# Expert weights laid out by rows of every expert, one spread of routing weights a stage, and another order of norm and projections

## The chip, the cores and the metric

The kernel runs on the 8 cores of one Trainium2 chip, as one program on each. Four sequences of 512 tokens are computed; two cores share a sequence and nothing is exchanged between cores. The metric is the device time of the slowest core in microseconds (us).

## The reference, cut to what matters

Two layers, each an attention and a mixture of experts, with residuals and layer norms. The change is about the two expert parts:

```python
# layer 0: 8 experts, F = 256, weights [E, D, F], [E, F, D], D = 256, 512 tokens a core
weights = golden_weights(x, Wr, temperature)          # [token, 8]
# layer 1: 16 experts of 176 rows, top 4, and shared experts of 352 rows, 256 tokens a core
h = silu(einsum('td,edh->teh', xf, w1)) * einsum('td,edh->teh', xf, w3)
y = einsum('teh,ehd,te->td', h, w2, cw)                # routed, scaled by cw
z = silu(xf @ sw1) * (xf @ sw3) @ sw2                  # shared, not scaled
return y + z
```

Ahead of each stands `(x - mean) / sqrt(var + eps)` over the 256 features. All experts are computed for all tokens, and the hidden values are multiplied by the routing weight, which is zero for experts that are not chosen.

## The kernel before

x stands in SBUF as tiles of 128 tokens. Every product of float32 values is made of three fp32r matmuls (`mm3`, its lines 71 to 73): each operand is split in a rounded high part and a low rest.

The expert part is `experts`, run with 4 tiles (512 tokens) in layer 0 and 2 tiles (256 tokens) in layer 1. The hidden rows are cut in chunks of 128: 16 chunks in layer 0 (two chunks an expert), 25 in layer 1 (22 of routed rows, of which most hold rows of one or two experts, then 2.75 of shared rows). For a chunk c:

- its weights (gate, up and down, 384 KB) come by DMA from the SP queue into a ring slot; ScalarE rounds them (`high`, L158) and POOL makes the low part (`low`, L164). The ring has 8 slots, and 17 in layer 1; a slot is loaded again after `used` of its last chunk.
- PE makes the gate and up products (`up(c)`: 12 matmuls over all tokens); ScalarE applies Silu (L663); VectorE multiplies (`gated(c)`, L732).
- PE spreads the routing weights over the chunk's 128 rows (`spread(c)`, L800): a bf16 matmul of a selector matrix `sel[:, c]` with the turned weights `wT`, into bank 6 or 7 of PSUM. In layer 0 two chunks share one spread (8 in all), in layer 1 each chunk has its own (25). A spread from the third on waits until the bank's last reader is done (`scaled`).
- VectorE multiplies (h, L763), ScalarE rounds h (`h_hi`, L681), VectorE makes the rest (`low(c)`: `h_lo`, L756), and PE makes `down(c)`: 12 matmuls of 256 columns in layer 0, 6 in layer 1, which accumulate over all chunks in banks 0 and 1.

The gate and up products run `ahead` chunks (4 in layer 0, 8 in layer 1) before the down products. At the stage's start the routing (`golden_route`, `top_route`) runs on VectorE while PE makes the first products; it ends with the three bf16 parts of the weights (`wx`, last part L750), which PE turns (L855), ScalarE copies (`wT`, L676), and the first spread uses. POOL waits for `wx` (`routed`) and goes on with the low parts of the next chunks, and in layer 0 with the weights of the second attention, before it comes to chunk 8.

The order on each engine is written out by hand, and waits are semaphores. Ahead of layer 0's experts the first attention ends with two halves of its output projection (`projected(0)`, `projected(1)`, which need `y_lo` of their half, L428); VectorE adds each to x (`added`, L455). The norm runs in the same two halves f (HT = 2 tiles each): `moments(f)` (L693, L697, L700), ScalarE's Ln and Exp, then `normalised(f)`, which is three small steps (L705 to L707) and the normalisation (L709); PE transposes (L817), ScalarE and VectorE split, PE makes the router's products (L823). While PE waits it runs `keep_clock`, matmuls that nothing reads (L80). In layer 1 a half is one tile (HT = 1).

## Time and profile before

| | us |
|---|---|
| median of 3 runs | 255.83 (255.67 to 256.22) |
| the profiled execution | 256.54 |
| its span on the slowest core | 254.2 |
| spans of the other cores | 251.9 to 254.2 |
| busy: PE, VectorE, ScalarE, POOL | 234.5, 180.7, 127.2, 123.6 |

The span counts from the first to the last instruction of a core. Starts in the timeline are from the span's start. A matmul's own duration contains the way through the array; what it costs a busy PE is the distance to the next start. A row's bracket says how long the engine was idle before it and what ended that.

### The profile page before, as it was taken

To read this page: it belongs to the slowest core of one execution; us is meant where nothing else is said; L and a number is where in the kernel's file an instruction comes from. 1 tells how busy PE (TensorE), PEld (TensorE's weight loads), DVE (VectorE), ACT (ScalarE), POOL (GpSimd) and SP (SyncE) were. 2 spreads that over 40 slices of the span, in tenths; PEclk is the share of its full clock that TensorE was granted. 3 is DMA by queue.
4 is the path that set the end of the run, shared out by engine and by line. 5 is a ranking of instruction groups with operands and counts; after the bars stand their busy time and mean duration, and the time that the engine had idled before them with its cause. 6 is when DMAs were issued, how large, how long until landed. Compare 5 with 4: busy or idle time off the path is not lost.

```text
span 254.2 us, 4692 instructions; the slowest of 8 cores (251.9 to 254.2 us)
## 1 busy us (share of the span) xinstructions
PE 234.5 (92%) x1686; PEld 186.5 (73%) x1686; DVE 180.7 (71%) x443; ACT 127.2 (50%) x251; POOL 123.6 (49%) x137
## 2 busy tenths in 40 slices
PE   7598998799999999999899999989979989999994
PEld 2577865487787888889378545655738979999993
DVE  2879777667895758555868787882576989965472
ACT  2479963252435344437151357857425466666341
POOL 7318860202998444449600368205514079998200
PEclk9799999999999999999999999999999999999999
DMA  6999400970033241427600000000049405660001
GB/s 143 285 319 295 159 3 0 274 233 3 0 86 102 63 124 64 125 62 170 204 0 0 3 0 1 4 0 4 0 140 259 160 1 143 177 163 19 3 0 41
DMA packets 10166, 24.35 MB, mean 96 GB/s; under 512 B 1824, under 2 KB 3360, under 8 KB 10016
## 3 DMA queue, kind: packets, MB, share of 16 engines
q1 hardware_dynamic: 10144, 24.07, 32.5%
q8 instruction: 13, 0.21, 0.3%
q14 instruction: 9, 0.07, 0.1%
HBM read 23.80 MB, written 0.26 MB: 95 GB/s over the span
## 4 chain that ended last, share of the span: by engine, by line
PE 62%; DVE 20%; POOL 7%; ACT 5%; issue 3%; DMA 2%; SPq 0%; DVEq 0%; ACTq 0%
PE psum L71 14%; PE psum L72 13%; PE psum L73 13%; PE psum L80 3%; PE psum L1423 3%; POOL ring_lo L164 2%; PE psum L1461 2%; PE psum L1447 2%; DMA x<-in_x 2%; DVE psum L1272 2%; PE psum L527 2%; PE psum L800 2%; POOL l_w_lo L117 2%; DVE x_gat L732 1%; PE psum L1450 1%
## 5 line engine op out<-in xcount | busy, mean ns | idle before, releaser
L164 POOL TENSOR_TENSOR ring_lo<-ring_raw,ring_hi 128x128 fp32r<-128x128 f32 (+2 forms) x96 | 88.0, 950 | 59.7 <-ACT ring_hi L158 26.5
L71 PE MATMUL psum<-x_xT_hi,ring_hi 128*128 128x256 f32 (+1 forms) x166 | 56.8, 342 | 0.4 <-POOL ring_lo L164 0.4
L72 PE MATMUL psum<-x_xT_lo,ring_hi 128*128 128x256 f32 (+1 forms) x166 | 53.5, 323 | 0.0
L73 PE MATMUL psum<-x_xT_hi,ring_lo 128*128 128x256 f32 (+1 forms) x166 | 53.5, 322 | 0.0
L756 DVE TENSOR_TENSOR x_h_lo<-x_h,x_h_hi 128x256 fp32r<-128x256 f32 (+1 forms) x41 | 42.1, 1027 | 1.6 <-ACT x_h_hi L681 1.6
L663 ACT ACTIVATE x_sil<-psum 128x256 f32<-128x256 f32 (+1 forms) x41 | 18.9, 466 | 44.6 <-PE psum L73 44.5
L732 DVE TENSOR_TENSOR x_gat<-psum,x_sil 128x256 f32<-128x256 f32 (+1 forms) x41 | 21.5, 525 | 24.0 <-PE psum L73 23.3
L158 ACT ACTIVATE ring_hi<-ring_raw 128x768 fp32r<-128x768 f32 x41 | 33.6, 838 | 5.0 <-DMA ring_raw<-in_f 5.0
L71 PEld LDWEIGHTS psum<-x_xT_hi,ring_hi 128*128 128x128 f32 x166 | 31.5, 190 | 3.2 <-POOL ring_lo L164 0.7
L73 PEld LDWEIGHTS psum<-x_xT_hi,ring_lo 128*128 128x128 f32 x166 | 31.2, 188 | 2.8
L72 PEld LDWEIGHTS psum<-x_xT_lo,ring_hi 128*128 128x128 f32 x166 | 31.4, 189 | 2.3
L71 PE MATMUL psum<-ring_hi,x_h_hi 128*128 128x256 f32 x114 | 32.7, 287 | 0.0
L72 PE MATMUL psum<-ring_lo,x_h_hi 128*128 128x256 f32 x114 | 31.9, 279 | 0.0
L73 PE MATMUL psum<-ring_hi,x_h_lo 128*128 128x256 f32 x114 | 31.7, 278 | 0.0
L681 ACT ACTIVATE x_h_hi<-x_h 128x256 fp32r<-128x256 f32 (+1 forms) x41 | 20.3, 496 | 8.1 <-DVE x_h L763 4.7
L763 DVE TENSOR_TENSOR x_h<-psum,x_gat 128x256 f32<-128x256 f32 (+1 forms) x41 | 21.3, 519 | 3.2 <-PE psum L800 3.0
L80 PE MATMUL psum<-conb 128*128 128x512 bf16 (+1 forms) x85 | 21.6, 380 | 1.0 <-DVE x L775 0.8
L71 PEld LDWEIGHTS psum<-ring_hi,x_h_hi 128*128 128x128 f32 x114 | 21.5, 189 | 0.7 <-DVE x_h_lo L756 0.2
L72 PEld LDWEIGHTS psum<-ring_lo,x_h_hi 128*128 128x128 f32 x114 | 21.5, 188 | 0.5
L73 PEld LDWEIGHTS psum<-ring_hi,x_h_lo 128*128 128x128 f32 x114 | 21.4, 188 | 0.0
L1272 DVE CUSTOM_DVE_ANT_0 psum<-psum,conb 128x512 f32<-128x512 f32 (+1 forms) x32 | 17.3, 579 | 2.4 <-PE psum L1423 2.3
L1142 ACT ACTIVATE a_prob<-psum 128x512 f32<-128x512 f32 x24 | 14.2, 597 | 8.0 <-PE psum L1450 7.9
(307 smaller groups left out, 413.7 us busy)
## 6 DMA issues: line engine op xcount, KB each, us to landing
ring_raw<-in_f SPq DMA_DIRECT2D x41, 384.0 KB, 4.7
l_rope<-in_rope SPq DMA_DIRECT2D x1, 1092.5 KB, 10.7
e_sel<-in_sel SPq DMA_DIRECT2D x1, 800.0 KB, 12.8
l_w_raw<-in_w SPq DMA_DIRECT2D x1, 768.0 KB, 5.5
con<-in_con SPq DMA_DIRECT2D x1, 528.5 KB, 7.7
x<-in_x SPq DMA_DIRECT2D x2, 256.0 KB, 4.2
a_w_raw<-in_w SPq DMA_DIRECT2D x1, 512.0 KB, 7.5
e_sel<-in_sel SPq DMA_DIRECT2D x1, 512.0 KB, 8.4
```

The costliest lines, as they stand in the source:

```text
L71: pe.matmul(out, w_hi, x_hi, start=first, stop=False, skip_group_check=True)
L72: pe.matmul(out, w_hi, x_lo, start=False, stop=False, skip_group_check=True)
L73: return pe.matmul(out, w_lo, x_hi, start=False, stop=last, skip_group_check=True)
L80: pe.matmul(unread, left, right, start=True, stop=True, skip_group_check=True)
L158: act.activation(self.of(c).hi[:, :], self.of(c).raw[:, :], ACT.Copy).then_inc(self.s["high"], 1)
L164: last = pool.tensor_tensor(self.of(c).lo[:, part], self.of(c).raw[:, part], self.of(c).hi[:, part].bitcast(f32), ALU.subtract)
L663: act.activation(sil[c % DEEP][:, :], gate_at(c), ACT.Silu).then_inc(s["silu"], 1)
L681: act.activation(h_hi[c % HB][:, :], h[c % HB][:, :], ACT.Copy).then_inc(s["h_hi"], 1)
L732: dve.tensor_tensor(gat[c % NG][:, :], up_at(c), sil[c % DEEP][:, :], ALU.mult).then_inc(s["gated"], 1)
L756: dve.tensor_tensor(h_lo[c % HB][:, :], h[c % HB][:, :], h_hi[c % HB][:, :].bitcast(f32), ALU.subtract).then_inc(s["h_lo"], 1)
L763: dve.tensor_tensor(h[c % HB][:, :], bank(6 + spread_of[c] % 2)[:, 0:n], gat[c % NG][:, :], ALU.mult).then_inc(s["scaled"], 1)
L1272: last = dve.tensor_tensor_reduce(score, score, later, 1.0, -BIG, ALU.add, ALU.max, mx[:, slot, h:h + 1])
```

## The change

- The rows of the experts are laid out on the host so that each chunk of 128 holds 16 rows of each of the 8 experts (layer 0), or 8 rows of each of the 16 (layer 1; its 2816 routed rows fill 22 chunks). Row p of every routed chunk then belongs to the same expert, so one selector of 128 x 128 and one spread serve the stage. Its result stays in bank 6.
- The selectors' DMAs shrink from 512 and 800 KB to 32 KB each.
- Shared chunks (the last 3 of layer 1) are no longer multiplied by one: ScalarE and VectorE read the gated product itself.
- `roots` is split off `normalised`. In layer 0 the order on VectorE is roots(0), second addition, moments(1), normalised(0), roots(1), normalised(1); in layer 1 it is as before. Of the six filler matmuls ahead of the second half's transposes one stays in layer 0.
- The first attention's first addition stands ahead of `rest(1)`.
- In layer 1 the gate product of chunk 8 is made before the wait for `wx`, and its up product before the first spread.

```diff
--- before.py
+++ after.py
@@ -445,8 +445,8 @@
         gated(1)
         rest(0)
         scaled(1)
+        added(dve, 0)
         rest(1)
-        added(dve, 0)
 
     def added(dve, f):
 
@@ -621,12 +621,8 @@
     at_fold = C_FOLD0 if n_exp == E0 else C_FOLD1
     fold = con[0:2 * n_exp, at_fold:at_fold + n_exp]
     logits = bank(6)[:, 0:tiles * n_exp]
-    spread_of = {}
-    spreads = []
-    for c in range(chunks):
-        if not (n_exp == E0 and c % (F0 // P)):
-            spreads.append(c)
-        spread_of[c] = len(spreads) - 1
+    routed_chunks = n_exp * (F0 if n_exp == E0 else F1) // P
+    weights = bank(6)[:, 0:n]
 
     def gpsimd(pool):
         pool.wait_ge(small_in, small_dmas)
@@ -643,6 +639,9 @@
     turned = lambda f: bank(2 + f)[:, 0:KC * HT * P].rearrange("p (k t) -> p k t", k=KC)
 
     spare = (conb[:, M_ID:M_ID + P], conb[:, M_Q:M_Q + T])
+    by_half = HT > 1
+
+    h_of = lambda c: h[c % HB] if c < routed_chunks else gat[c % NG]
 
     def scalar(act):
         for f in range(2):
@@ -675,10 +674,13 @@
         act.wait_ge(s["wT_psum"], 1)
         act.activation(wT[:, :], bank(7)[0:WR, :].bitcast(bf16)[:, 0:n], ACT.Copy).then_inc(s["wT"], 1)
         for c in range(chunks):
-            act.wait_ge(s["scaled"], c + 1)
+            if c < routed_chunks:
+                act.wait_ge(s["scaled"], c + 1)
+            else:
+                act.wait_ge(s["gated"], c + 1)
             if c >= HB:
                 act.wait_ge(stream.s["used"], first_chunk + c - HB + 1)
-            act.activation(h_hi[c % HB][:, :], h[c % HB][:, :], ACT.Copy).then_inc(s["h_hi"], 1)
+            act.activation(h_hi[c % HB][:, :], h_of(c)[:, :], ACT.Copy).then_inc(s["h_hi"], 1)
             if c in rounded:
                 stream.high(act, first_chunk + rounded[c])
             if c + ahead < chunks:
@@ -699,12 +701,14 @@
             dve.wait_ge(s["moments"], f + 1)
             dve.tensor_scalar(ve[:, tiles_of(f)], mv[:, tiles_of(f), 1], EPS, None, ALU.add).then_inc(s["var_eps"], 1)
 
-        def normalised(f):
+        def roots(f):
             of_half = tiles_of(f)
             dve.wait_ge(s["rstd0"], f + 1)
             step(dve.scalar_tensor_tensor(n1[:, of_half], r0[:, of_half], -0.5, r0[:, of_half], ALU.mult, ALU.mult))
             step(dve.tensor_tensor(n2[:, of_half], n1[:, of_half], ve[:, of_half], ALU.mult))
             step(dve.scalar_tensor_tensor(rstd[:, of_half], n2[:, of_half], 1.5, r0[:, of_half], ALU.add, ALU.mult))
+
+        def normalised(f):
             for i in range(f * HT, (f + 1) * HT):
                 last = dve.tensor_scalar(xhat[:, i, :], x[:, i, :], mv[:, i, 0:1], rstd[:, i:i + 1], ALU.subtract, ALU.mult)
             last.then_inc(s["xhat"], 1)
@@ -714,15 +718,21 @@
             dve.tensor_tensor(xT_lo[:, :, of(f)], turned(f), xT_hi[:, :, of(f)].bitcast(f32), ALU.subtract).then_inc(s["xT_lo"], 1)
 
         moments(0)
-        add_second(dve, 1)
+        if by_half:
+            roots(0)
+            add_second(dve, 1)
+            moments(1)
+        else:
+            add_second(dve, 1)
+            roots(0)
         normalised(0)
-        moments(1)
+        if not by_half:
+            moments(1)
+        roots(1)
         normalised(1)
         rest(0)
         rest(1)
         step(dve.memset(wx[:, :, 3 * n_exp:], 0.0))
-        if n_exp == E1:
-            step(dve.memset(wx[:, :, 3 * E1:3 * E1 + 1], 1.0))
 
         def gated(c):
             dve.wait_ge(s["up_psum"], c + 1)
@@ -753,14 +763,15 @@
 
         def low(c):
             dve.wait_ge(s["h_hi"], c + 1)
-            dve.tensor_tensor(h_lo[c % HB][:, :], h[c % HB][:, :], h_hi[c % HB][:, :].bitcast(f32), ALU.subtract).then_inc(s["h_lo"], 1)
-
+            dve.tensor_tensor(h_lo[c % HB][:, :], h_of(c)[:, :], h_hi[c % HB][:, :].bitcast(f32), ALU.subtract).then_inc(s["h_lo"], 1)
+
+        dve.wait_ge(s["spread_psum"], 1)
         for c in range(chunks):
-            dve.wait_ge(s["gated"], c + 1)
-            dve.wait_ge(s["spread_psum"], spread_of[c] + 1)
-            if c >= HB:
-                dve.wait_ge(s["h_lo"], c - HB + 1)
-            dve.tensor_tensor(h[c % HB][:, :], bank(6 + spread_of[c] % 2)[:, 0:n], gat[c % NG][:, :], ALU.mult).then_inc(s["scaled"], 1)
+            if c < routed_chunks:
+                dve.wait_ge(s["gated"], c + 1)
+                if c >= HB:
+                    dve.wait_ge(s["h_lo"], c - HB + 1)
+                dve.tensor_tensor(h[c % HB][:, :], weights, gat[c % NG][:, :], ALU.mult).then_inc(s["scaled"], 1)
             if c >= 1:
                 low(c - 1)
             if c + ahead - 1 < chunks:
@@ -792,13 +803,6 @@
             product(c, "gate_psum", tt, done)
             product(c, "up_psum", tt, done)
 
-        def spread(c):
-            if c in spreads:
-                m = spread_of[c]
-                if m >= 2:
-                    pe.wait_ge(s["scaled"], spreads[m - 1])
-                pe.matmul(bank(6 + m % 2)[:, 0:n], sel[:, c * P:(c + 1) * P], wT[:, :], start=True, stop=True).then_inc(s["spread_psum"], 1)
-
         def down(c):
             slot = stream.of(first_chunk + c)
             pe.wait_ge(s["h_lo"], c + 1)
@@ -831,12 +835,14 @@
                 last = pe.matmul(logits[:, i * n_exp:(i + 1) * n_exp], lgT[:, i * P:(i + 1) * P], fold, start=(i == 0), stop=True, skip_group_check=True)
             last.then_inc(s["logits"], 1)
 
-        by_half = HT > 1
         pe.wait_ge(small_in, small_dmas)
         for f in range(2):
             for step in ("stats", "var_eps", "rstd0"):
                 pe.wait_ge(s[step], f + 1)
-                keep_clock(pe, bank(5), *spare)
+                if f == 0 or not by_half:
+                    keep_clock(pe, bank(5), *spare)
+            if f == 1 and by_half:
+                keep_clock(pe, bank(5), *spare, 1)
             transposed(f)
         pe.wait_ge(s["r_lo"], 1)
         pe.wait_ge(s["xT_lo"], 1)
@@ -850,18 +856,18 @@
         product(0, "up_psum")
         for c in range(1, ahead):
             up(c)
+        if not by_half:
+            product(ahead, "gate_psum")
         pe.wait_ge(s["wx"], 1)
         for i in range(tiles):
             last = pe.transpose(bank(7)[0:WR, :].bitcast(bf16)[:, i * P:(i + 1) * P], wx[:, i, :], conb[:, M_ID:M_ID + P])
         last.then_inc(s["wT_psum"], 1)
-        product(ahead, "gate_psum")
+        product(ahead, "gate_psum" if by_half else "up_psum")
         pe.wait_ge(s["wT"], 1)
-        spread(0)
-        spread(1)
-        product(ahead, "up_psum")
+        pe.matmul(weights, sel[:, :], wT[:, :], start=True, stop=True).then_inc(s["spread_psum"], 1)
+        if by_half:
+            product(ahead, "up_psum")
         for c in range(chunks):
-            if c + 2 < chunks:
-                spread(c + 2)
             if 1 <= c < chunks - ahead:
                 up(c + ahead)
             if c >= 1:
@@ -1615,7 +1621,7 @@
         for tag, chunks, n_exp in (("e0", CH0, E0), ("e1", CH1, E1)):
             router = sb(f"{tag}_router_raw", [P, KC, n_exp]), sb(f"{tag}_router", [P, KC, 2, n_exp], f32r)
             side = sb(f"{tag}_side", [P, E1 + E0 * E0 + E1 * E1 + G1 * G1])
-            sel = sb(f"{tag}_sel", [WR, chunks * P], bf16)
+            sel = sb(f"{tag}_sel", [WR, P], bf16)
             small.append((router, side, sel, sems(nc, lasting, tag, "small_in")["small_in"], 80 if n_exp == E0 else 64))
         with ExitStack() as place:
             a0 = sems(nc, first, "a0", A0_SEMS)
@@ -1649,7 +1655,7 @@
             else:
                 sp.dma_start(side[:, 0:E1], dram["ebias"].broadcast_to([P, E1])).then_inc(came, 16)
             sp.dma_start(side[:, E1:], dram["tie"]).then_inc(came, 16)
-            sp.dma_start(sel[:, :], dram[f"sel{layer}"].rearrange("r c p -> r (c p)").bitcast(bf16)).then_inc(came, 16)
+            sp.dma_start(sel[:, :], dram[f"sel{layer}"].bitcast(bf16)).then_inc(came, 16)
 
         with nc.Block() as block:
             @block.sync
@@ -1767,17 +1773,10 @@
                                 stack[HALF * (HPT * t + hh) + e, at + 32 * hh + 8 * c + e] = 1.0
     conb = np.zeros((P, M_N), np.float32)
     conb[:, M_ID:M_ID + P] = np.eye(P)
-    sel0 = np.zeros((WR, CH0, P), np.float32)
-    sel1 = np.zeros((WR, CH1, P), np.float32)
-    for sel, nch, e_n, f in ((sel0, CH0, E0, F0), (sel1, CH1, E1, F1)):
-        for c in range(nch):
-            for j in range(P):
-                e = (c * P + j) // f
-                if e < e_n:
-                    for part in range(3):
-                        sel[part * e_n + e, c, j] = 1.0
-                elif e_n == E1 and c * P + j < E1 * F1 + SH1:
-                    sel[3 * E1, c, j] = 1.0
+    sel0, sel1 = np.zeros((WR, P), np.float32), np.zeros((WR, P), np.float32)
+    for sel, e_n in ((sel0, E0), (sel1, E1)):
+        for part in range(3):
+            sel[part * e_n + p // (P // e_n), p] = 1.0
     tie = np.zeros((P, E0 * E0 + E1 * E1 + G1 * G1), np.float32)
     at = 0
     for n in (E0, E1, G1):
@@ -1824,12 +1823,21 @@
         u = up.reshape(KC, P, chunks, P).transpose(2, 1, 0, 3).reshape(chunks, P, KC * P)
         return np.ascontiguousarray(np.concatenate([g, u, down.reshape(chunks, P, D)], 2))
 
-    side = lambda w: w.transpose(1, 0, 2).reshape(D, -1)
-    host["f0"] = by_chunk(side(a["L0_ffn_Wg"]), side(a["L0_ffn_Wu"]), a["L0_ffn_Wd"].reshape(-1, D), CH0)
+    def side(w):
+
+        n_exp, _, f = w.shape
+        return w.reshape(n_exp, D, f * n_exp // P, P // n_exp).transpose(1, 2, 0, 3).reshape(D, n_exp * f)
+
+    def below(w):
+
+        n_exp, f, _ = w.shape
+        return w.reshape(n_exp, f * n_exp // P, P // n_exp, D).transpose(1, 0, 2, 3).reshape(n_exp * f, D)
+
+    host["f0"] = by_chunk(side(a["L0_ffn_Wg"]), side(a["L0_ffn_Wu"]), below(a["L0_ffn_Wd"]), CH0)
     n1 = CH1 * P
     host["f1"] = by_chunk(pad(np.concatenate([side(a["L1_ffn_w1"]), a["L1_ffn_sw1"]], 1), D, n1),
                           pad(np.concatenate([side(a["L1_ffn_w3"]), a["L1_ffn_sw3"]], 1), D, n1),
-                          pad(np.concatenate([a["L1_ffn_w2"].reshape(-1, D), a["L1_ffn_sw2"]], 0), n1, D), CH1)
+                          pad(np.concatenate([below(a["L1_ffn_w2"]), a["L1_ffn_sw2"]], 0), n1, D), CH1)
     host["r0"] = by_rows(a["L0_ffn_Wr"])
     host["temp"] = a["L0_ffn_temperature"].reshape(1, 1)
     host["r1"] = by_rows(np.ascontiguousarray(a["L1_ffn_gate_w"].T))
```

## Rows read from the trace of the kernel before

**Rows 1.** The page: granted clock in 40 slices, in tenths of full speed.

```profile
PEclk9799999999999999999999999999999999999999
```

**Rows 2.** The cores' spans and mean clocks, cores 3 and 5.

```profile
core 3: 251.9 us, clock 0.999
...
core 5: 254.2 us, clock 0.993
```

**Rows 3.** Timeline of PE around one spread of each layer: start, us, instruction.

```profile
96.42 0.27 PE L73 MATMUL psum<-ring_hi,x_h_lo 128*128 128x256 f32 x1
...
97.00 0.39 PE L72 MATMUL psum<-x_xT_lo,ring_hi 128*128 128x512 f32 x1
...
238.52 0.28 PE L73 MATMUL psum<-ring_hi,x_h_lo 128*128 128x256 f32 x1
...
238.88 0.28 PE L72 MATMUL psum<-x_xT_lo,ring_hi 128*128 128x256 f32 x1
```

**Rows 4.** The source line of the spreads: shortest/median/longest ns, starts, forms.

```profile
L800 PE MATMUL psum<-x_wT,e_sel x33: 272/283/392, 63.9 to 247.5; 128*128 128x256 bf16 x25, 128*128 128x512 bf16 x8
```

**Rows 5.** Timeline of VectorE, POOL and PE, layer 0: weights and chunk 8.

```profile
61.63 0.18 DVE L750 CAST x_wx<-x_rest 128x32 bf16<-128x32 f32 x1
...
61.90 3.64 POOL L164 TENSOR_TENSOR ring_lo<-ring_raw,ring_hi 128x768 fp32r<-128x768 f32 x2 [12.06 <-DVE x_wx L750]
...
79.42 0.50 PE L71 MATMUL psum<-x_xT_hi,ring_hi 128*128 128x512 f32 x1 [0.41 <-POOL ring_lo L164]
```

**Rows 6.** Waits in 62 to 122 us: us in total, times, longest.

```profile
ACT ring_hi L158 <- DMA ring_raw<-in_f: 5.0, 8, 1.0
```

**Rows 7.** Timeline of PE, VectorE and POOL at the start of layer 1's loop.

```profile
208.66 0.38 PE L71 MATMUL psum<-ring_hi,x_h_hi 128*128 128x256 f32 x1
...
206.94 1.65 DVE L756 TENSOR_TENSOR x_h_lo<-x_h,x_h_hi 128x256 fp32r<-128x256 f32 x1
...
211.18 1.40 DVE L756 TENSOR_TENSOR x_h_lo<-x_h,x_h_hi 128x256 fp32r<-128x256 f32 x1
...
213.17 1.40 DVE L756 TENSOR_TENSOR x_h_lo<-x_h,x_h_hi 128x256 fp32r<-128x256 f32 x1
...
206.47 1.83 POOL L164 TENSOR_TENSOR ring_lo<-ring_raw,ring_hi 128x768 fp32r<-128x768 f32 x1
```

**Rows 8.** Timeline of VectorE and PE in layer 1's tail.

```profile
243.10 0.43 DVE L732 TENSOR_TENSOR x_gat<-psum,x_sil 128x256 f32<-128x256 f32 x1 [1.17 <-PE psum L73]
...
243.78 0.42 DVE L756 TENSOR_TENSOR x_h_lo<-x_h,x_h_hi 128x256 fp32r<-128x256 f32 x1
...
244.25 0.38 PE L71 MATMUL psum<-ring_hi,x_h_hi 128*128 128x256 f32 x1
```

**Rows 9.** Timeline of VectorE in the norm ahead of layer 0's experts.

```profile
40.55 0.69 DVE L428 TENSOR_TENSOR a_y_lo<-a_y,a_y_hi 128x512 fp32r<-128x512 f32 x1 [0.70 <-ACT a_y_hi L317]
...
42.94 0.17 DVE L700 TENSOR_SCALAR x_ve<-x_mv 128x2 f32<-128x2 f32 x1
...
43.62 0.16 DVE L705 SCALAR_TENSOR_TENSOR x_n<-x_r 128x2 f32<-128x2 f32 x1
...
46.59 0.16 DVE L705 SCALAR_TENSOR_TENSOR x_n<-x_r 128x2 f32<-128x2 f32 x1 [0.51 <-ACT x_r L652]
...
47.18 0.73 DVE L709 TENSOR_SCALAR x_xhat<-x,x_mv,x_rstd 128x256 f32<-128x256 f32 x2
```

**Rows 10.** Timeline of PE in the same norm: fillers, then the first half's transposes.

```profile
42.82 1.47 PE L80 MATMUL psum<-conb 128*128 128x512 bf16 x6
45.00 0.66 PE L817 MATMUL psum<-con,x_xhat 128*128 128x128 f32 x4 [0.71 <-DVE x_xhat L709]
```

**Rows 11.** Kernel start: PE and clock of core 5, PE of core 3.

```profile
8.72 0.84 PE L467 MATMUL psum<-con,a_xhat 128*128 128x128 f32 x4 [2.25 <-DVE a_xhat L350]
...
9.00:12.40 3.40, 3.09 (x16) 2.69 (x14) 2.88 (x8) 1.71 (x3) 2.10 (x4) 0.50 1.00 316
...
7.67 0.65 PE L467 MATMUL psum<-con,a_xhat 128*128 128x128 f32 x4 [1.31 <-DMA con<-in_con]
```

The columns of a stretch (second row of rows 11): its bounds and length, busy us (instructions) of PE, weight loads, VectorE, ScalarE and POOL, the granted clock, the DMA share and GB/s.

## The prediction

> **What bounds the kernel now.** I read the page first: the span is 254.2 us, TensorE (PE) is busy nearly everywhere, and its granted clock is near full in all slices but the second [rows 1]. The times of the cores say how far they differ: from 251.9 to 254.2 us, with mean clocks of 0.999 and 0.993 [rows 2]. The profiled execution took 256.54 us, 2.3 us more than its span and 0.7 us more than the median of the runs, 255.83 us. What I work out is a difference inside the span, and I take it off the median.
>
> The change touches four places: the layer-0 expert stage (62 to 121 us), the layer-1 expert stage (204 to 251 us), the norm ahead of the layer-0 experts (39 to 50 us), and two early DMAs. In each I looked for what ends last there.
>
> **1. The price of one spread on PE.** In the layer-1 loop the matmuls start 0.118 us apart. The last one before a spread starts at 238.52 and the second one behind it at 238.88: 0.36 us for three steps, so a 256-column spread takes one step of 0.118 us [rows 3], not the 0.28 us of its own duration [rows 4]. In layer 0 the same distance is 97.00 - 96.42 = 0.58 us: one step of 0.118 and two of 0.235 us, so a 512-column spread takes 0.235 us [rows 3]. There are 33 spreads, 8 wide and 25 narrow [rows 4]; one of each stays. Removed: 7 x 0.235 = 1.65 us and 24 x 0.118 = 2.83 us, 4.5 us in all. That is the ceiling; the question is how many of them lie on the path.
>
> **2. Layer 0: the first three give nothing.** The last part of the routing weights is written at 61.63; that releases POOL (61.90), which then works through two chunks' low parts and the layer-1 weights before it comes to the low part of chunk 8. PE starts chunk 8 at 79.42, after 0.41 us idle on POOL [rows 5]. So chunk 8 starts 17.8 us after the routing weights, whatever PE saved before. Three of the seven removed spreads stand ahead of it; PE would wait 0.41 + 3 x 0.235 = 1.1 us instead of 0.41. The four behind it (chunks 8, 10, 12 and 14) stand where PE never idles: 4 x 0.235 = 0.94 us. The last of them may give less, since in the tail ScalarE rounds ring slots between its h_hi, and it waits for their DMA (8 times, 5.0 us in total [rows 6]); VectorE's last h_lo follows it. I take 0.85 us for the four, with 0.7 and 0.94 as ends.
>
> **3. Layer 1: the start gives nothing.** Moving the gate product of chunk 8 ahead of the wait for wx fills PE's idle there with six matmuls (0.70 us), and three spreads fall away before the first down product. But that product needs h_lo of chunk 0. VectorE issues it at 206.94 and it takes 1.65 us (0.42 us late in the stage, when POOL is done [rows 8]), because POOL's low part of 206.47 runs until 208.30; the down product starts at 208.66 [rows 7]. VectorE's start of the chain depends on the turned routing weights and the first spread, for which nothing moves: the up product now stands where the gate product stood. So down(0) stays at 208.66, and what PE has saved by then it idles away: some 1.6 us in one or two pieces. The move is hidden, and so are three spreads. To gain here h_lo would have to be issued before 206.47, half a microsecond earlier than it is, and nothing removed stands on that chain.
>
> **4. Layer 1: the loop and its tail.** From 208.66 PE runs without idling. 21 of the removed spreads stand there. VectorE, held by POOL, makes one h_lo every 2.0 us in the first part (211.18, 213.17 [rows 7]); PE needs one every 18 x 0.118 = 2.12 us after the change (2.24 now). So PE stays last, with 0.12 us to spare. In the tail, where only down products are left, PE would go at 0.70 us a chunk and VectorE at 0.68 (two steps, 243.10 to 243.78 [rows 8]). There the last gated product (243.10) comes ahead of h_lo of chunk 17, and PE's second down after the last up already starts only at 244.25 [rows 8], 0.16 us late; the two spreads in front of it go into that wait. 21 - 2 = 19, 19 x 0.118 = 2.24 us. Ends: 1.9 (three more lost in the tail) and 2.5.
>
> The three shared chunks lose a multiplication of 0.34 us each on VectorE in that tail. PE sets the pace there, so this is worth nothing; if PE did not, it would be worth up to 1.0 us, which I count in the upper end of the gain. The memset that goes is 0.06 us in a wait of VectorE.
>
> **5. The norm ahead of layer 0.** Today VectorE waits 0.70 us for y_hi (until 40.55), then does y_lo, adds the first half (41.16), takes its moments (variance at 42.94), adds the second half, makes the roots of the first half (43.62), normalises it, takes the second half's moments, waits 0.51 us for ScalarE (until 46.59) and normalises the second half at 47.18 [rows 9]. After: the first addition (0.61 us) fits into the wait of 0.70 us, since its projection ended at 39.9. The roots of the first half must then wait for ScalarE with nothing beside them: 43.62 - 42.94 = 0.68 us from the variance, of which 0.08 was due anyway, so +0.60. The wait of 0.51 us is filled by normalising the first half, and two hand-overs of 0.03 us go. Sum: -0.61 + 0.60 - 0.51 - 0.05 = -0.57 us, so the second half is normalised at 46.6 instead of 47.2. From there to the logits and to the routing weights the chain is as before, and through rows 5 POOL and chunk 8 move with it: 0.57 us, all of it on the path. Y_lo of the second half may start 0.05 us later; its projection has 0.5 us to spare. Ends: 0.3 and 0.7.
>
> In layer 1's norm the order stays what it was (HT = 1): nothing.
>
> **6. What the new order does to PE's clock.** The first half is normalised at 45.4 instead of 44.2 (variance at 42.25, roots until 43.5, addition and moments until 45.4). PE has filler matmuls until 44.29 and starts the first half's transposes at 45.00 today [rows 10]; after, at 46.2, so its idle grows from 0.7 to 1.9 us, and of six fillers behind those transposes one is left. Is that enough for the clock to fall? At the kernel's start core 5 idles 2.25 us around two short bursts, and the clock is 0.50 from 9.0 to 12.4; core 3, which idled 1.31 us there with some more work beside it, kept its clock [rows 11]. The new stretch, 1.9 us idle, four transposes, one filler and again 0.4 us idle, lies between those rows, nearer to the first one. If it falls for as long as there, transposes, router and first products run at 1.2 GHz: the second transposes end 0.45 us later, and PE's fixed sequence of four router matmuls and six of the gate product before the second half's router takes twice its 1.17 us. The second half's router then starts near 50.7 instead of 49.5 us: 1.0 to 1.3 us lost, and POOL and chunk 8 with it. PE itself has the 1.1 us of part 2 to spare and adds nothing.
> The Trainium skill (TensorE: Matmul & The Clock Gate, Part 1) says that the throttled state is the default and activity releases it, which speaks against this half of the change; the trace's start agrees.
>
> **7. The early DMAs.** 480 and 768 KB of selectors go (512 to 32, 800 to 32 KB). They are issued at 8.6 and 16.7 us, behind all that layer 0's attention waits for; ScalarE's 8 waits for the ring's DMA [rows 6] all come later than 62 us. Nothing, with 0.2 us as the upper end.
>
> **How the numbers follow.** Case A, the clock holds: 0.57 + 0.85 + 2.24 = 3.66 us, 252.2 us. Case B, it falls on at least one of the cores that end last: 3.66 - 1.2 = 2.4 us, 253.4 us. The time is that of the slowest of eight cores, and five of them end within 0.3 us of each other at different phases of the clock, so one of them is enough. B is the likeliest, and my forecast is 253.4 us.
>
> **The rivals.**
> A: 252.2 us, chance 0.30. For it: no slice behind the second shows a fall today [rows 1]. Against it: none has an idle of 1.9 us either.
> B: 253.4 us, chance 0.45.
> C, layer 1's spreads were hidden anyway, because VectorE sets the loop once PE is faster: only the norm's 0.57 and layer 0's 0.85 us stay, 254.4 us, or 255.6 us with a fall; chance 0.12. For it: VectorE goes from one h_lo to the next without a wait until 220. Against it: its pace is 2.0, not 2.24 us.
> D, more than the sum: the first h_lo is issued ahead of POOL's instruction of 206.47 and the first down product comes one such instruction, 1.83 us, earlier: 252.2 - 1.8 = 250.4 us, or 251.6 us with a fall; chance 0.07. Against it: it is issued half a microsecond behind that point, and nothing on its chain goes. The Trainium skill (SBUF — State Buffer, the section on SBUF's two separate sides) says that VectorE with two SBUF inputs and GpSimd take their shared ports as an exclusive lock for a whole instruction; by that rule D comes whole or not at all, and the h_lo rows agree.
> E, slower: the same mechanism as C, but worse. With PE closer behind, each h_lo meets a POOL instruction and the loop's pace becomes VectorE's. It decides from a pace of 2.24 + (0.57 + 0.85 - 1.2 + 0.5)/16 = 2.29 us a chunk with a fall and 2.36 without; at 2.45 over 16 chunks it costs 3.4 us against today's pace, and with the 1.4 us of the other parts the time is 257.8 us. Against it: POOL's own 1.83 us an instruction and VectorE's 0.34 + 0.34 + 0.42 leave it near 2.0. Chance 0.06.
> That the change doesn't do what it says is no case of its own: the diff leaves one spread a stage.
>
> **Range and chances.** The range reaches from A's gain with the upper ends (251.7) to the near side of C (254.6); most of D, E and the rest of C stay outside. A measurement of this kernel can tell about 0.2%, 0.5 us, from no change. Faster by more: A, B, D and C without a fall, 0.90. Same: C with a fall and a mild E, 0.05. Slower: E, 0.05.
>
> **What would show it.** One L800 instruction a stage. PE's idle before chunk 8 of layer 0 near 1.1 us, and 17.8 us from routing weights to chunk 8. Layer 1: PE idle some 1.6 us ahead of the first down product, and then 2.12 us a chunk. The norm: from y_lo of the second half to its normalisation 6.1 us instead of 47.18 - 40.55 = 6.6 us, and PE's first transposes behind an idle of 1.9 us. The granted clock of each core from 46 to 52 us decides between A and B. I would be wrong if chunk 8 did not follow POOL, or if the loop did not come to 2.12.

## The result, and the profile after

| | before | after |
|---|---|---|
| median, us (runs) | 256.11 (6) | 253.88 (6) |
| lowest to highest | 255.67 to 256.57 | 253.27 to 254.75 |
| ratio, 95% interval | 1 | 0.9916 [0.9895, 0.9936] |

The change takes 2.2 us off; 253.4 was forecast, in a range of 251.7 to 254.6. The profiled execution took 253.27 us, with a span of 251.1 us. In the kept trace of e1, and in many runs of e5 to e12, whole cores were granted a lower clock (0.81) from some moment on, so that some of those kernels have no ratio; stages are read only on cores that had the full clock in them.

The page of the changed kernel, granted clock in 40 slices of core 7, and the view of the cores:

```profile
PEclk9799999799999999999999999999999999999999
...
core 4: 248.9 us, clock 1.000
...
core 7: 251.1 us, clock 0.986
```

Against [rows 1] there is a second dip, in the eighth slice (44 to 50 us). Core 4, which has neither dip, ends 2.2 us ahead of core 7. Busy time says little: TensorE went from 234.5 to 230.3 us, while the time fell by 2.2.

What the change gained is read from distances between the same instructions in both traces, in us. Each column is one stretch; the last two are layer 1.

```
            y_lo to   to routing  to        to last    to next    layer 1: first   last up to
            2nd norm  weights     chunk 8   down       addition   down to last up  end of PE
before       6.97      14.12      17.79    41.25       63.40      33.42            8.47
after        6.36      14.14      17.77    40.38       63.62      31.40            8.08
after (b)    6.36      15.3-15.5  17.77    40.81       63.37      31.40            8.08
```

"2nd norm" is the normalisation of the second half's second tile, so that 6.97 here is the 47.18 - 40.55 = 6.63 us of [rows 9] and one tile more. "Last down" is the last L71 matmul of layer 0's last down product. "Next addition" starts anew, at the first addition of layer 0's result to x (0.62 us behind the last down), and ends at the first addition of the second attention's output. "Last up" is the last L71 matmul of the last up product. The two rows of after are not two kinds of cores but two values that each of three columns takes: 15.3 to 15.5 on cores 1, 3 and 7, and 40.81 with 63.37 on cores 0, 2, 3 and 5.

The row of before is not the only value either. It had 41.25 on five cores and 41.5 to 41.9 on the others (core 6, with 41.91, already waits 0.39 us ahead of its last down product). In layer 1 it had 33.42 on five cores and 33.11 on cores 1, 6 and 7, and 8.46 to 8.57 to the end. The stretch from the routing weights to the first down product of layer 1 stayed at 4.23 us.

**The norm.** Timeline of VectorE, core 7, after:

```profile
39.71 0.69 DVE L455 TENSOR_TENSOR x<-x,psum 128x512 f32<-128x512 f32 x1
40.32 0.69 DVE L428 TENSOR_TENSOR a_y_lo<-a_y,a_y_hi 128x512 fp32r<-128x512 f32 x1
...
42.67 0.16 DVE L707 SCALAR_TENSOR_TENSOR x_n<-x_r 128x2 f32<-128x2 f32 x1 [0.51 <-ACT x_r L651]
...
46.35 0.73 DVE L713 TENSOR_SCALAR x_xhat<-x,x_mv,x_rstd 128x256 f32<-128x256 f32 x2
```

Against [rows 9]: the addition stands in the old wait, the wait for ScalarE has moved to the first half's roots, and the second half's wait is gone. The rows have what step 5 of the prediction said.

**TensorE in the same stretch**, core 7, timeline and then the stretch of the fallen clock (columns as in [rows 11]):

```profile
45.91 0.66 PE L821 MATMUL psum<-con,x_xhat 128*128 128x128 f32 x4 [1.86 <-DVE x_xhat L713]
46.41 0.38 PE L80 MATMUL psum<-conb 128*128 128x512 bf16 x1
47.15 1.00 PE L821 MATMUL psum<-con,x_xhat 128*128 128x128 f32 x4 [0.36 <-DVE x_xhat L713]
...
49.10 0.41 PE L72 MATMUL psum<-x_xT_lo,ring_hi 128*128 128x256 f32 x1
```

```profile
47.31:50.73 3.42, 3.42 (x17) 2.70 (x17) 1.70 (x4) 0.60 (x1) 1.68 (x1) 0.50 0.94 262
```

TensorE idles 1.86 us where it idled 0.71 [rows 10], and from 47.31 its granted clock is 0.50 (1.2 GHz): a matmul of 256 columns takes 0.41 us in place of 0.28. In the same stretch core 0, at 1.00, made 25 matmuls and core 7 made 17:

```profile
47.31:50.73 3.42, 3.15 (x25) 2.63 (x26) 1.76 (x4) 1.18 (x2) 1.75 (x1) 1.00 1.03 304
```

**Layer 0, chunk 8.** Timeline of POOL and PE, core 5, after:

```profile
60.56 3.64 POOL L164 TENSOR_TENSOR ring_lo<-ring_raw,ring_hi 128x768 fp32r<-128x768 f32 x2 [12.10 <-DVE x_wx L760]
...
71.79 1.51 POOL L115 CAST l_wo_hi<-l_wo_raw 128x1024 fp32r<-128x1024 f32 x1
73.38 2.40 POOL L117 TENSOR_TENSOR l_wo_lo<-l_wo_raw,l_wo_hi 128x1024 fp32r<-128x1024 f32 x1
75.75 4.52 POOL L164 TENSOR_TENSOR ring_lo<-ring_raw,ring_hi 128x768 fp32r<-128x768 f32 x2
```

```profile
78.08 0.50 PE L71 MATMUL psum<-x_xT_hi,ring_hi 128*128 128x512 f32 x1 [1.09 <-POOL ring_lo L164]
```

The idle ahead of chunk 8 is 1.09 us in place of 0.41 [rows 5]: the three spreads ahead of it became waiting, as the distance of 17.77 us says. It is POOL that sets it, with the second attention's weights (71.79 to 75.78) queued ahead of chunk 8's low part.

**Layer 0's end.** Timeline of ScalarE, VectorE and PE, core 5, after:

```profile
115.32 0.85 ACT L158 ACTIVATE ring_hi<-ring_raw 128x768 fp32r<-128x768 f32 x1 [1.25 <-DMA ring_raw<-in_f]
116.08 0.61 ACT L683 ACTIVATE x_h_hi<-x_h 128x512 fp32r<-128x512 f32 x1
...
116.72 0.94 DVE L766 TENSOR_TENSOR x_h_lo<-x_h,x_h_hi 128x512 fp32r<-128x512 f32 x1 [1.60 <-ACT x_h_hi L683]
```

```profile
117.72 0.38 PE L71 MATMUL psum<-ring_hi,x_h_hi 128*128 128x256 f32 x1 [0.18 <-DVE x_h_lo L766]
```

The last h_hi is queued on ScalarE behind the rounding of a ring slot whose DMA has not landed. Where that wait is 1.25 us, the last h_lo is late and TensorE, now earlier, waits for it; on core 4 the wait is 0.66 and TensorE does not wait. The bracket counts 0.18 us as idle; by the distances of starts this last down product comes 0.43 us later, which is the difference between 40.81 and 40.38.

**Layer 1.** Timelines of PE, then of VectorE and POOL, core 5, after:

```profile
204.77 0.38 PE L71 MATMUL psum<-x_xT_hi,ring_hi 128*128 128x256 f32 x1 [0.73 <-POOL ring_lo L164]
206.86 0.39 PE L71 MATMUL psum<-ring_hi,x_h_hi 128*128 128x256 f32 x1 [0.42 <-DVE x_h_lo L766]
...
209.78 0.29 PE L71 MATMUL psum<-x_xT_hi,ring_hi 128*128 128x256 f32 x1
...
237.19 0.28 PE L71 MATMUL psum<-x_xT_hi,ring_hi 128*128 128x256 f32 x1
...
240.42 0.39 PE L71 MATMUL psum<-ring_hi,x_h_hi 128*128 128x256 f32 x1 [0.24 <-DVE x_h_lo L766]
```

```profile
205.08 1.72 DVE L766 TENSOR_TENSOR x_h_lo<-x_h,x_h_hi 128x256 fp32r<-128x256 f32 x1
...
207.40 1.40 DVE L766 TENSOR_TENSOR x_h_lo<-x_h,x_h_hi 128x256 fp32r<-128x256 f32 x1
...
204.68 1.85 POOL L164 TENSOR_TENSOR ring_lo<-ring_raw,ring_hi 128x768 fp32r<-128x768 f32 x1
```

Two starts of gate products in before, PE, core 5:

```profile
209.50 0.36 PE L71 MATMUL psum<-x_xT_hi,ring_hi 128*128 128x256 f32 x1
...
240.93 0.37 PE L71 MATMUL psum<-x_xT_hi,ring_hi 128*128 128x256 f32 x1
```

The first down product still waits for h_lo of chunk 0, which takes 1.72 us. From 209.78 to 237.19 the first gate matmuls of 14 chunks lie (237.19 - 209.78) / 13 = 2.11 us apart; in before they lay 2.245 apart (209.50 to 240.93 in 14 steps, core 5). That mean holds for the five cores with 33.42; on the three with 33.11 the second half of the loop runs at 2.21 us a chunk in place of 2.25. What decides between the two is not shown. In the tail one wait of 0.24 us is left.

### The profile page after: what moved, and what is told of

It reads as the page before. It is cut to its first block, busy times and chain, and to the rows that moved or that the text cites. A ratio compares the mean times of both kernels' runs of the same rounds, so it can differ in the third digit from the quotient of the medians.

```text
span 251.1 us, 4611 instructions; the slowest of 8 cores (248.9 to 251.1 us)
## 1 busy us (share of the span) xinstructions
PE 230.3 (92%) x1650; PEld 184.4 (73%) x1650; DVE 185.2 (74%) x439; ACT 127.3 (51%) x251; POOL 124.2 (49%) x137
## 4 chain that ended last, share of the span: by engine, by line
PE 61%; DVE 19%; POOL 7%; ACT 5%; issue 4%; DMA 3%; SPq 1%; DVEq 0%; ACTq 0%
PE psum L71 14%; PE psum L72 13%; PE psum L73 13%; PE psum L1429 3%; PE psum L80 3%; DMA con<-in_con 3%; POOL ring_lo L164 2%; PE psum L1467 2%; PE psum L1453 2%; DVE psum L1278 2%; PE psum L527 2%; POOL l_w_lo L117 2%; DVE x_gat L742 1%; PE psum L1456 1%; ACT a_q_stack L1136 1%
## 5 line engine op out<-in xcount | busy, mean ns | idle before, releaser
L71 PE MATMUL psum<-x_xT_hi,ring_hi 128*128 128x256 f32 (+1 forms) x166 | 54.7, 329 | 1.8 <-POOL ring_lo L164 1.8
L766 DVE TENSOR_TENSOR x_h_lo<-x_h,x_h_hi 128x256 fp32r<-128x256 f32 (+1 forms) x38 | 46.8, 1231 | 1.6 <-ACT x_h_hi L683 1.6
L662 ACT ACTIVATE x_sil<-psum 128x256 f32<-128x256 f32 (+1 forms) x41 | 18.9, 466 | 40.9 <-PE psum L73 40.8
L71 PEld LDWEIGHTS psum<-x_xT_hi,ring_hi 128*128 128x128 f32 x166 | 31.5, 190 | 4.8 <-POOL ring_lo L164 2.2
L71 PE MATMUL psum<-ring_hi,x_h_hi 128*128 128x256 f32 x114 | 32.1, 282 | 0.7 <-DVE x_h_lo L766 0.7
L683 ACT ACTIVATE x_h_hi<-x_h 128x256 fp32r<-128x256 f32 (+1 forms) x38 | 19.1, 502 | 7.2 <-DVE x_h L774 5.5
L71 PEld LDWEIGHTS psum<-ring_hi,x_h_hi 128*128 128x128 f32 x114 | 21.4, 188 | 1.5 <-DVE x_h_lo L766 1.1
L774 DVE TENSOR_TENSOR x_h<-psum,x_gat 128x256 f32<-128x256 f32 (+1 forms) x38 | 19.9, 525 | 2.9 <-PE psum L867 2.9
L80 PE MATMUL psum<-conb 128*128 128x512 bf16 x80 | 20.4, 379 | 1.1 <-DVE x L786 0.8
```

Source lines behind the costliest of these rows:

```text
L71: pe.matmul(out, w_hi, x_hi, start=first, stop=False, skip_group_check=True)
L80: pe.matmul(unread, left, right, start=True, stop=True, skip_group_check=True)
L662: act.activation(sil[c % DEEP][:, :], gate_at(c), ACT.Silu).then_inc(s["silu"], 1)
L683: act.activation(h_hi[c % HB][:, :], h_of(c)[:, :], ACT.Copy).then_inc(s["h_hi"], 1)
L766: dve.tensor_tensor(h_lo[c % HB][:, :], h_of(c)[:, :], h_hi[c % HB][:, :].bitcast(f32), ALU.subtract).then_inc(s["h_lo"], 1)
L774: dve.tensor_tensor(h[c % HB][:, :], weights, gat[c % NG][:, :], ALU.mult).then_inc(s["scaled"], 1)
```

## The experiments

All kernels from e2 on, but e4, start from the changed kernel with the fillers of e2 in it ("base e2"; e3 has the old fillers). Distances are in the order of the table above.

### The order of the norm, and the clock: e1 to e4

e1 is the changed kernel again. Expected:

> The changed kernel once more, beside the next three on the same chip. My theory: 2.2 us under the kernel before; on each core the stretch from the second half's normalisation to the routing weights of layer 0 is 14.1 us where the clock holds and 15.3 to 15.5 us where it is halved behind the idle of 1.9 us, and the slowest core is one with a halved clock there or at the start. Rival (the missing part of the gain lies elsewhere, in the loop or in layer 0's tail): the cores with and without a fall end at the same distance from their routing weights.

Measured: 0.9911 [0.9877, 0.9945]. The gain repeats. The distances by core that were expected of it could not be read at full clock in its kept trace; those of the changed kernel above, and e2 and e4, stand in for them.

e2 fills TensorE's idle time in the new order, 13 fillers in place of 6 ahead of the first transposes, 2 in place of 1 behind them:

```diff
                 if f == 0 or not by_half:
-                    keep_clock(pe, bank(5), *spare)
+                    keep_clock(pe, bank(5), *spare, 4 if by_half and step == "rstd0" else 2)
+                    if by_half and step == "rstd0":
+                        pe.wait_ge(s["rstd0"], 1)
+                        keep_clock(pe, bank(5), *spare, 5)
             if f == 1 and by_half:
-                keep_clock(pe, bank(5), *spare, 1)
+                keep_clock(pe, bank(5), *spare, 2)
```

> Thirteen filler matmuls instead of six ahead of the first half's transposes and two instead of one behind them, in layer 0's norm; nothing else. My theory (the clock falls because PE idles 1.9 us): no core shows a fall between 40 and 60 us, 14.1 us from the second half's normalisation to the routing weights on all of them, and 0.5 to 1.2 us under the changed kernel. Rival (the fall comes from the phase of other work, or it costs nothing at the end): same time as the changed kernel, within 0.3 us. Rival (the fillers delay the transposes): first transposes later than 5.6 us behind the start of the second y_lo, and the time rises.

Measured: 0.9854 [0.9829, 0.9878] beside e1 on one chip, with medians of 252.65 and 254.54 us over the runs that the ratios use. Core 7's timeline of PE and the same stretch as above:

```profile
42.57 2.98 PE L80 MATMUL psum<-conb 128*128 128x512 bf16 x13
45.89 0.66 PE L821 MATMUL psum<-con,x_xhat 128*128 128x128 f32 x4 [0.34 <-DVE x_xhat L713]
```

```profile
47.31:50.73 3.42, 3.15 (x26) 2.62 (x25) 1.67 (x4) 1.18 (x2) 1.67 (x1) 1.00 0.97 246
```

The transposes start at the same 45.9, so fillers cost nothing; no core falls between 40 and 60 us, and the second norm is 14.14 us ahead of the routing weights on all eight. The same holds for all eight cores of each kept trace of the later kernels that have these fillers (e5 to e12), 72 cores with e2's, while without them 3 of 8 (the changed kernel) and 2 of 8 (e4) fall. The stage distance of a core with a fall is 1.2 to 1.4 us longer (15.32, 15.35, 15.54 against 14.14). The two intervals of e1 and e2 just touch; the stage distances say that what the fillers bought is the clock.

e3 has the new layout with the old order and the old fillers (`added` behind `rest(1)`, `add_second` and `roots(0)` before `normalised(0)`, `moments(1)` behind it).

> The new weight layout with one spread a stage, the unscaled shared chunks and the moved gate product; the order of norm, additions and fillers in layer 0 as in the kernel before. My theory (the layout is worth 0.4 to 0.9 us in layer 0 and 2.4 us in layer 1, the norm order 0.6 us less what the clock takes): no fall after 14 us, 6.96 us from y_lo to the second normalisation, 3.0 us under the kernel before, so some 0.7 us under the changed kernel. Rival (the norm order is a gain as a whole): 0.3 to 0.6 us above the changed kernel.

Measured: 0.9866 [0.9842, 0.9889]; y_lo to second norm 6.97 as before, no fall behind 14 us, 31.39 in layer 1. So the layout alone gives what the whole change gives, or more. Its median of 253.20 us also stands beside the 252.65 of e2, which has the new order and the clock kept. The difference is near the 0.61 us of the stage, but the two intervals overlap for the most part, so that in the time as a whole the gain of the order is not shown even with the fillers.

e4 is the kernel before with the new order and its fillers alone.

> The kernel before with the order of norm, additions and fillers of the changed one, and nothing of the layout. My theory: y_lo to second normalisation 6.35 us instead of 6.96, a halved clock behind it on some cores, which costs them 1.2 us: 0.3 to 0.7 us above the kernel before. Rival (the new order gains 0.6 us): 255.5 us. Chunk 8 of layer 0 follows the routing weights by 17.8 us by either.

Measured: 1.0015 [0.9991, 1.0038]. Core 4 of it, timeline of PE and the stretch:

```profile
45.93 0.65 PE L827 MATMUL psum<-con,x_xhat 128*128 128x128 f32 x4 [1.86 <-DVE x_xhat L711]
```

```profile
47.35:50.76 3.41, 3.41 (x17) 2.66 (x17) 1.67 (x4) 0.60 (x1) 1.65 (x1) 0.50 0.98 231
```

The norm's 0.61 us are there on every core (6.36), cores 0 and 4 fall (15.27 and 15.33 in place of 14.15), and they are the slowest two, 254.1 and 254.7 us. The time is that of the slowest core, so the reordering as it was made is worth nothing.

### Which spreads were on the path: e5, e6

Spreads that nothing reads, of the width of the stage, are put back at old places of the loop: e5 at five places that steps 2 and 3 of the prediction called hidden (layer 0 ahead of chunk 8: steps 0, 2, 4; layer 1: steps 0 and 1), e6 at 25 others (layer 0: 6, 8, 10, 12; layer 1: 2 to 22).

```diff
         for c in range(chunks):
+            if (c in (0, 2, 4)) if by_half else (c < 2):
+                pe.matmul(bank(7)[:, 0:n], sel[:, :], wT[:, :], start=True, stop=True)
```

(The edit of e5; e6 has the same line with its own places.)

> The kernel of e2 (with the fillers) with five spreads put back as matmuls into a bank that nobody reads: three in layer 0 ahead of chunk 8 (at 0, 2 and 4 of the loop) and two in layer 1 ahead of the first down product. My theory (they stand in front of waits on POOL and on h_lo): the time of e2; PE's idle before chunk 8 falls from 1.08 to 0.4 us, and 17.8 and 4.2 us stay the distances from the routing weights to chunk 8 and to the first down product. Rival (every spread costs its columns): 3 x 0.235 + 2 x 0.118 = 0.9 us more.

Measured in e5, all cores: 14.14, 17.78, 40.4 or 40.8 (41.2 on core 7), 4.23, 31.38, 8.09, spans 248.4 to 249.8 us (e2: 248.7 to 251.1). TensorE's idle ahead of chunk 8 falls to 0.4 us (0.63 on cores 2 and 4), and the distances stay: the five spreads cost nothing. Core 7's 41.2 comes with a wait of 0.60 us for the last h_lo; why only there is not shown. The total, 251.97 us, rests on a single run and has no ratio.

> The kernel of e2 with the other 25 spreads put back, into a bank that nobody reads: four in layer 0 (loop 6, 8, 10, 12) and 21 in layer 1 (loop 2 to 22). My theory: 0.4 to 0.9 us in layer 0 and 2.4 us in layer 1, so 3.0 us more than e2, without any wait on VectorE coming with them. Rival (the gain of the layout came from the waits of the spreads and the fewer multiplications, not from PE's columns): the time of e2 within 0.5 us.

Measured in e6: 0.9959 [0.994, 0.9979], where e2 has 0.9854; 41.24, 33.43 and 8.57 us (core 0 has 41.48 and core 2 33.12, as some cores of before). The view of the added line, core 5:

```profile
L875 PE MATMUL psum<-x_wT,e_sel x25: 282/283/389, 85.9 to 245.5; 128*128 128x256 bf16 x21, 128*128 128x512 bf16 x4
```

The four wide ones cost 41.24 - 40.38 = 0.86 us, 0.21 each; 21 narrow ones cost 33.43 - 31.40 + 8.57 - 8.08 = 2.5 us, 0.12 each. With 25 instructions all that the two expert stages gained is gone again, although the waits of the old spreads and the multiplications of the shared chunks did not come back. The whole gain of the layout is therefore these 25 spreads.

### The start of layer 1: e9, e8

e9 puts chunk 8's gate product back behind the wait for `wx`, its up product behind the spread.

> Base is the changed kernel with more filler matmuls (e2). The gate product of chunk 8 in layer 1 goes back behind the wait for the routing weights, its up product behind the spread. Mine (the move is hidden, because the first down product waits for h_lo of chunk 0 and nothing on that chain moves): first down product 4.2 us after the routing weights, the loop to the last up product 31.4 us and the tail 8.1 us, all as in e2; the total within 0.2 us of e2 (0.985 of the kernel before). Rival (the move is on the path): the first down product up to 0.70 us later, 4.9 us, and the total 0.7 us up, 0.988.

Measured on cores 0 to 3: 4.24, 31.42 and 8.07 us (7.87 on core 1). The move is hidden.

In e8 POOL waits for the first h_lo before its second low part behind the routing weights:

```diff
                 for c in range(CH0 + RING + 1, CH0 + CH1):
+                    if c == CH0 + RING + 2:
+                        pool.wait_ge(experts1["h_lo"], 1)
                     stream.low(pool, c)
```

> The kernel of e2, and in layer 1 POOL starts its second low part behind the routing weights only when the first h_lo is done. My theory (the first h_lo takes 1.7 us because POOL's instruction holds the shared port): it takes 0.4 us, the first down product comes 0.7 us earlier (bound by PE's chunk 9 then), but the next low parts come 0.9 us later and PE waits for chunk 10, so the time is within 0.3 us of e2. Rival (the 1.7 us have another cause, such as ScalarE's h_hi): h_lo stays above 1.2 us.

Measured: 3.65 in place of 4.23 us to the first down product, then 31.87 in place of 31.40 to the last up. Core 5, VectorE, then PE:

```profile
204.38 0.41 DVE L766 TENSOR_TENSOR x_h_lo<-x_h,x_h_hi 128x256 fp32r<-128x256 f32 x1
```

```profile
206.78 0.38 PE L71 MATMUL psum<-x_xT_hi,ring_hi 128*128 128x256 f32 x1 [0.32 <-POOL ring_lo L164]
```

Alone, this h_lo takes 0.41 us, beside POOL 1.72. But POOL's next low part is now the later one, and TensorE waits for it two chunks on. Of 0.58 us 0.47 is given back. The Trainium skill (SBUF — State Buffer, the section on SBUF's separate sides) says that whichever of a two-input VectorE instruction and a GpSimd one starts first has the shared ports for its whole instruction; by that rule h_lo, issued second, has to wait for POOL's end. The traces agree: in the changed kernel POOL's instruction runs from 204.68 to 206.53, and h_lo, issued at 205.08, ends at 206.80, 0.27 us behind it.

### POOL's queue in layer 0: e7 and e12

e7 moves the split of the second attention's output weights (3.9 us of POOL in the rows above) from ahead of chunk 8's low part to the end of layer 0.

```diff
+
+    def split_wo(pool):
         pool.wait_ge(s["wo_in"], 16)
         wo.split(pool, s["wo_hi"], 1, s["wo"])
 
     def pads(pool):
+        split_wo(pool)
```

> The kernel of e2, and POOL splits the second attention's output weights (3.9 us) behind layer 0's last low part instead of ahead of chunk 8's. My theory (POOL's queue sets chunk 8's start): the wait before chunk 8 goes, 16.7 instead of 17.8 us from the routing weights to chunk 8, and 1.0 us less in all; what is late next is the ring's DMA and ScalarE in layer 0's tail, which may take back some tenths. Rival (chunk 8 waits for its DMA or for ScalarE's rounding): 17.8 us stay.

(`pads` runs on POOL behind layer 0's last low part.) Measured: 0.9815 [0.9773, 0.9857], from two runs. TensorE no longer waits ahead of chunk 8, which comes 16.5 us behind the routing weights in place of 17.8, and from the routing weights to the last down it is 56.8 to 57.4 us in place of 58.1 to 58.6. The next stage takes 64.04 in place of 63.6. Where that 0.4 goes is seen in the norm of the second attention, core 1 of e7:

```profile
116.54 6.33 POOL L164 TENSOR_TENSOR ring_lo<-ring_raw,ring_hi 128x128 fp32r<-128x128 f32 x15
```

```profile
120.35 0.38 DVE L1218 TENSOR_TENSOR a_n<-a_n,a_ve 128x4 f32<-128x4 f32 x1
120.76 0.38 DVE L1219 SCALAR_TENSOR_TENSOR a_roots<-a_n,a_r 128x4 f32<-128x4 f32 x1
121.17 0.97 DVE L1221 TENSOR_SCALAR a_xr<-x,a_mv,a_roots 128x256 f32<-128x256 f32 x2
```

and core 5 of e2, where POOL was done at 123.44:

```profile
123.49 0.17 DVE L1218 TENSOR_TENSOR a_n<-a_n,a_ve 128x4 f32<-128x4 f32 x1
123.69 0.17 DVE L1219 SCALAR_TENSOR_TENSOR a_roots<-a_n,a_r 128x4 f32<-128x4 f32 x1
123.89 0.74 DVE L1221 TENSOR_SCALAR a_xr<-x,a_mv,a_roots 128x256 f32<-128x256 f32 x2
```

The earlier this norm comes, the more of it runs beside POOL's low parts for layer 1. POOL is done with these 62.6 us behind the routing weights in the changed kernel, on core 4 with its 40.38 as on core 5 with its 40.81, and 63.45 us behind them in e7 (core 1), where the split was put ahead of them. It is also why cores with 40.38 have 63.6 and those with 40.81 have 63.37: half of the 0.43 us is taken back. From the weights to the next addition, without the 0.62 us between the two stretches, e7 takes 120.8 to 121.4 us and e2 121.7 to 122.0: 0.8 us less as a mean over the cores.

e12 puts the same split into POOL's pauses behind the low parts of chunks 9 and 11, and ScalarE's second last rounding of layer 0 behind the last h_hi:

```diff
                 for c in range(RING, CH0):
                     stream.low(pool, c)
+                    if c in (RING + 1, RING + 3):
+                        pad_rotary(pool, (c - RING - 1) // 2)
@@ (ScalarE's part of the file)
-            if c in rounded:
-                stream.high(act, first_chunk + rounded[c])
+            late = by_half and c >= chunks - 2
+            for k in ((c - 1, c) if late and c == chunks - 1 else () if late else (c,)):
+                if k in rounded:
+                    stream.high(act, first_chunk + rounded[k])
```

> Base e2, with two edits outside the change: POOL splits the second attention's output weights in its pauses behind the low parts of chunks 9 and 11 (3.5 us that stood ahead of chunk 8's low part), and ScalarE rounds the ring slot of its second last step of layer 0 behind the last h_hi, not ahead of it. From e7, where the split stood at the end of layer 0 instead: chunk 8 no longer waits, routing weights to the last chunk's first down product 56.8 in place of 58.1 us; there 0.45 us of it was given back in the second attention's norm, whose small VectorE instructions ran beside POOL. Mine: the 1.3 us come as in e7, and the norm gives nothing back (63.6 us or less from the addition of the last layer-0 products to the addition of the next stage, not 64.05), and the cores on which the last h_lo was late by 0.4 us fall in with the others: total 1.3 to 1.7 us under e2, 0.979 to 0.980 of the kernel before. Rival (the pauses of POOL are needed: the low parts of chunks 12 and 13 come late and TensorE waits for them): no more than e7's 0.87 us, 0.982, with idle time of TensorE released by POOL in layer 0.

(Cut: `pads` with a step of 0 or 1 makes the high or the low part of the split.) Measured: 56.75 to 56.79 us from the routing weights to the last down on all eight cores, 1.36 less than e2's better value and no second value any more; 63.61 us for the next stage on cores 2 and 3, which kept the clock until 195 us. TensorE has no wait in layer 0 between the weights and the end of the downs. Core 2, POOL and VectorE:

```profile
79.03 1.50 POOL L1606 CAST l_wo_hi<-l_wo_raw 128x1024 fp32r<-128x1024 f32 x1
...
88.08 2.40 POOL L1610 TENSOR_TENSOR l_wo_lo<-l_wo_raw,l_wo_hi 128x1024 fp32r<-128x1024 f32 x1
```

```profile
114.65 0.91 DVE L768 TENSOR_TENSOR x_h_lo<-x_h,x_h_hi 128x512 fp32r<-128x512 f32 x1 [0.39 <-ACT x_h_hi L683]
```

By the stages it is 58.14 + 63.6 - 56.78 - 63.61 = 1.35 us ahead of e2. The next stage takes nothing back here, since POOL itself is done 61.3 us behind the routing weights (core 2). The two edits were not run apart; that the second value went with ScalarE's order is argued from the row of h_lo. The kernel has no ratio to the kernel before, so the total that was forecast for it, 0.979 to 0.980, is not shown, and the version with the lowest measured ratio is e7.

### What was thought to be worth nothing: e10, e11

e10 has the shared chunks multiplied again (`routed_chunks = chunks`); the shared part of its output is scaled by routing weights. e11 loads the selectors at their old size.

> Base e2. The three shared chunks of layer 1 are multiplied by the spread weights again (VectorE gets its three instructions back; the shared part of the result is then scaled by a routed expert's weight, which the computation does not ask for). Mine (TensorE sets the pace of the tail): from the last up product to the end of the last product 8.1 us as in e2 or up to 0.2 more, since the last h_lo are closer to their products than anything else there; total within 0.3 us of e2. Rival (VectorE sets the tail): three instructions of 0.34 us, the tail 9.1 us and the total 1.0 us up, 0.989.

> Base e2. The selectors are loaded at their old size again (512 and 800 KB in place of 32 and 32), only the first 128 columns are used. Mine: nothing in any stage (transfers at 8 to 17 us that nothing waits for); total within 0.2 us of e2. Rival (the transfers share the 16 DMA engines with what the first attention waits for): the first attention's end, start of the second half's y_lo, 0.2 to 1 us later.

Measured, e10, cores 4 and 5: 31.42 and 8.07 us. e11, cores 2, 3, 6 and 7: 6.36, 14.15, 17.77, 40.39, 31.40 and 8.07. Both as e2. Ahead of the norm, y_lo of the second half starts at 38.84 to 39.26 us in e11 and at 38.89 to 39.33 in e10, on the cores whose clock had no dip at the kernel's start; such cores of e2 have 39.13 to 40.27, so the larger transfers make nothing late.

## Why the prediction held, and where it did not

- **Step 1 (price of a spread)** holds as a mean. 15 spreads stood between the first down product of layer 1 and the last up product: (33.42 - 31.40) / 15 = 0.135 us each on five cores, (33.11 - 31.40) / 15 = 0.114 on three, where I had 0.118. In e6, 21 of them cost 0.12 each. That before runs its loop at two paces I did not see, as I read one core.
- **Step 2 (layer 0)**: three spreads nothing (e5), idle 1.1 us ahead of chunk 8 (1.09), 17.8 us from the weights (17.77), 0.85 us for the four (0.87 where TensorE does not wait at the end). The tail's doubt was right in kind and larger than I took it: half the cores wait for the last h_lo and gain only 0.44. What I had not seen is the next stage, in which half of the difference is given back or taken by POOL. Net, on core 5's values: 41.25 + 63.40 - 40.81 - 63.37 = 0.47 us, on the others 0.65, where I had 0.85.
- **Step 3 (start of layer 1)**: right in effect, 4.23 us before and after, e5 and e9. The idle came to 0.73 + 0.42 = 1.15 us on core 5, not 1.6.
- **Step 4 (loop and tail)**: 33.42 - 31.40 + 8.47 - 8.08 = 2.41 us on core 5, and 2.1 to 2.2 on the three cores with 33.11, where I had 2.24. The two spreads that I let vanish in the wait of the tail did vanish: from the sixteenth down product to the eighteenth it is 244.25 - 242.43 = 1.82 us before and 240.42 - 238.60 = 1.82 after. TensorE stayed the last; rival C, VectorE as the bound, is out: its h_lo come 1.99 us apart, TensorE's chunks 2.11. The shared chunks' multiplication and the smaller DMAs gave nothing (e10, e11).
- **Step 5 (norm)**: 0.61 where I had 0.57, by the rows named; from y_lo to the normalisation of the second half's first tile 6.03 us in place of 6.64, where I had 6.1.
- **Step 6 (clock)**: the idle is 1.86 us (1.9), and it did fall, on three cores of the profiled execution, which include the slowest; in each other run of the changed kernel at least one core has a mean clock of 0.987 or less, where one dip gives 0.993. That alone is no proof of this fall, since core 2 of e2 has 0.985 from the start alone. Price 1.2 to 1.4 us a core (1.0 to 1.3). Core by core it is no certainty: five cores with the same idle kept their clock. e2 shows that it was the idle, e4 that it eats the norm's gain. The prediction's "the trace's start agrees" says more than the row: core 5 was granted 1.00 from its first instruction to 9.0 us, and 0.50 only behind the idle of 2.25 us.

The sum for a core with a fall: 0.61 - 1.2 + 0.47 or 0.65 + 2.41 = 2.3 to 2.5 us, or 2.0 to 2.3 with layer 1's lower value of 2.1 to 2.2; measured 2.2. Case B was the case. The mechanism was right in its main steps; the closeness of the total owes something to luck, as layer 0 was put 0.2 to 0.4 us too high and layer 1, on the cores with 33.42, 0.17 too low. Rival D, an h_lo ahead of POOL, did not come by itself; e8 made it happen, and showed that its price of 1.83 us was far too high: an undisturbed h_lo brings 0.58 us to the first down product, which then follows TensorE's own work without a wait, and 0.1 us to the stage, since POOL's next low part is needed two chunks later.

## What to carry to other kernels

A removed instruction is worth its distance in the stretch where its engine never idles, and nothing ahead of a wait that another engine sets; putting dummy copies back at the one and the other kind of place prices both in two runs. When a reordering shortens a chain by half a microsecond, look at how long TensorE then idles, and at the slowest of the cores: here eight more fillers in idle time (e1 to e2, 1.9 us by the medians) were worth more than the 0.61 us of the reordering that made them needed, and leaving the order alone (e3) measured the same, within the noise, as both together. And when a stage gets shorter, follow what runs beside the next one: here a POOL queue whose end did not move took part of the gain back, and one whose end moved along (e12) took nothing. Look, too, at more than one core of the kernel before: here its loop had two paces, and a forecast from one core missed that.
